# A graph layer on one Trainium2 core: a second column tile, counts of edges by TensorE, offsets loaded from the table itself, and four more rows of a tile from Sync

## The chip, the cores and the metric

The kernel runs on one core of a Trainium2 chip. The metric is the device time of one execution in microseconds (us). Each of the core's engines (PE for TensorE, DVE for VectorE, ACT for ScalarE, POOL for GpSimd, SP for SyncE) runs its own stream of instructions, in order; they wait for each other by semaphores. A small q behind an engine's name (SPq, ACTq) is its sequencer, which also issues DMAs.

## The reference

```python
h = maximum(layernorm(x), 0)                           # x: 12500 nodes x 64, fp32
msg = relu(concatenate([h[src], edge_attr], 1) @ W_pre + b_pre)   # 212500 edges x 128
z_sum = segment_sum(msg, dst); deg = segment_sum(1, dst)          # per node, edges sorted by dst
z = z_sum / maximum(deg, 1)
out = x + where(deg > 0, relu(z @ W_up + b_up) + h, h)
```

## The kernel before

**Chunks and bodies.** The edges are sorted by target and taken in chunks of 512, each four tiles of 128 edges, one edge on a partition (J = 4 tiles). There are 415 chunks and a tail of 20 edges. 15 chunks are done ahead of the loop, the other 400 in 20 bodies of 20 chunks; u = 0 to 19 is the chunk's place in its body. Body 0 is written out; the others are loops on every engine (body 1 of SP is written out too).

**A chunk.** A buffer `comb` (a ring of ten) takes per tile 128 edges x 128 numbers: h of the edge's source and its own edge_attr. PE transposes the four tiles (`turn`, L680), DVE copies the result out of PSUM (`evacuate`, L1019), PE multiplies by W_pre (`multiply`, L686), DVE takes the maximum with the negative bias (`message`, L1025). DVE makes a one-hot of targets within a window of 64 nodes (`one_hot`, L1012), and PE multiplies the messages of the chunk before by it (`sum_window`, L713), which gives 128 x 64 sums in PSUM. DVE adds them to `acc` (L1038). For the numbers of edges DVE reduces the one-hot over its four tiles (L1035), and adds the 128 x 64 partial counts to the second half of `acc` (L1040); a later matmul with `b_last` (L721) sums those over the 128 partitions.

**Who brings h.** Of the 80 tiles of a body:
- 76 are gathered by POOL, one indirect DMA for a tile (L518), from `h_table` in HBM.
- 3 are "row tiles", the last tile of the chunks u = 3, 10 and 17 (`ROW_U`). Their 128 rows of 256 bytes are fetched one DMA for each row (L313): the first 52 by SP (`ROW_SP`), the other 76 by ACT. The rows' offsets are read into registers by a load (TENSOR_LOAD, L305) of at most 28 at a time (`ROW_LOAD`); SP's loads are of 28 and 24, ACT's of 28, 28 and 20. They are read from `row_at`, a row in SBUF on partition 0, which SP fetches for every body from a table in HBM (`row_table`, L416), once SP and ACT have done with the one before.
- 1 is a "column tile", the last tile of u = 18 (`COL_U`). DVE copies its 128 columns, one each (L998), out of a transposed table of nodes in SBUF, 8 in each chunk from u = 2 to 17, with places from a load of 8 (L990) out of `col_at`, which SP fetches too (L424). A mask `col_half` (SP, L425) chooses the half (`choose_half`, L1004); PE multiplies the columns with W_pre's first half (`multiply_cols`, L694 to L698).

**What sets the order.** Each engine's order is the code's. SP loads the edge_attr of chunk n (L328) once PE has transposed chunk n - 10 (semaphore `turned`), then issues a part of its rows of a row tile, 4 to 12 with every chunk; the tile of u = 17 is fetched in u = 17 to 19 and in u = 0 to 2 of the next body, and behind the last body SP issues that remainder in one run. POOL's gathers and ACT's row tiles wait for `turned` of the same ring too. ACT does nothing else in the loop (L629 is its first instruction of a row tile's wait). PE waits in `turn` for the edges, the gathers, and for SP's and ACT's rows in a chunk with a row tile.

Of the kernel before, what the change touches and what calls it, by code (L numbers as in the profile page):

```python
# [5 lines left out]
def gnn_kernel(nc, x, src, dst, edge, W_pre, b_pre, W_up, b_up, out):  # L6
# [41 lines left out]
    ROW_SP = 52  # L48
# [23 lines left out]
    COL_U = (18,)  # L72
    COL_AT = (range(2, 18),)
    COL_AHEAD = (7,)
# [53 lines left out]
    row_table = nc.dram_tensor("row_table", [BODIES, ROW_TILES * P], i32)  # L128

    col_table = nc.dram_tensor("col_table", [BODIES, COL_TILES * P], i32)  # L130
# [4 lines left out]
    with ExitStack() as ctx:  # L135
# [3 lines left out]
        def sem(name):  # L139
# [52 lines left out]
            "i (r e) -> i r e", r=ROW_TILES + COL_TILES)  # L192
        row_off = sb("row_off", [BODIES, ROW_TILES, P], i32)
        row_at = [sb(f"row_at{r}", [1, P], i32) for r in range(ROW_TILES)]

        col, col_h, col_half = ([sb(f"{name}{c}", [P, P]) for c in range(COL_TILES)] for name in ("col", "col_h", "col_half"))
        col_at, w_twice = [sb(f"col_at{c}", [1, P], i32) for c in range(COL_TILES)], sb("w_twice", [P, F])
# [4 lines left out]
        deg_win = sb("deg_win", [P, WIN])  # L202
# [36 lines left out]
        ps_tail_t, ps_tail_m, ps_tail_w = bank[6][:, 0:TAIL], bank[6][0:TAIL, P:P + F], bank[6][:, 2 * P:2 * P + WIN]  # L239
        ps_n = bank[6]  # L240
# [22 lines left out]
        row_src_in, row_off_made, row_table_stored = sem("row_src_in"), sem("row_off_made"), sem("row_table_stored")  # L263
        row_at_in = [sem(f"row_at_in{r}") for r in range(ROW_TILES)]
        rows_by_sp, rows_by_act = ([sem(f"rows_by_{name}{r}") for r in range(ROW_TILES)] for name in ("sp", "act"))
        sp_rows_begun, act_rows_begun = sem("sp_rows_begun"), sem("act_rows_begun")
        idx_loads_begun, gathers_begun = sem("idx_loads_begun"), sem("gathers_begun")
        col_off_made, col_table_stored = sem("col_off_made"), sem("col_table_stored")
        col_at_in, cols_copied, col_h_made = ([sem(f"{name}{c}") for c in range(COL_TILES)]
                                              for name in ("col_at_in", "cols_copied", "col_h_made"))  # L270
        nodes_turned, nodes_swapped, w_twice_made = sem("nodes_turned"), sem("nodes_swapped"), sem("w_twice_made")
        cols_begun = sem("cols_begun")
        turned, evacuated, multiplied = sem("turned"), sem("evacuated"), sem("multiplied")
        msg_ready, onehot_ready, summed, added = sem("msg_ready"), sem("onehot_ready"), sem("summed"), sem("added")
        deg_summed, deg_added = sem("deg_summed"), sem("deg_added")
# [43 lines left out]
        def _(sp):  # L319
# [65 lines left out]
            sp.wait_ge(row_off_made, 2)  # L385
            sp.dma_start(row_table[:, :], row_off[:, :, :].rearrange("i r p -> i (r p)")).then_inc(row_table_stored, 16)
# [22 lines left out]
            def load_rows_at(i, r):  # L409

                if not isinstance(i, int) or i > 1:
                    sp.wait_ge(rows_by_sp[r], ROW_BY_SP * (i - 1))
                    sp.sem_inc(sp_rows_begun, 1)
                    sp.wait_ge(rows_by_act[r], ROW_BY_ACT * (i - 1))
                    sp.sem_inc(sp_rows_begun, 1)
                sp.dma_start(row_at[r][:, :], row_table[bass.ds(i, 1), r * P:(r + 1) * P]).then_inc(row_at_in[r], 16)  # L416

            def load_cols_at(i, c):

                if not isinstance(i, int) or i > 1:  # L420
                    sp.wait_ge(col_h_made[c], i - 1)
                    sp.sem_inc(sp_rows_begun, 1)
                own = slice(c * P, (c + 1) * P)
                sp.dma_start(col_at[c][:, :], col_table[bass.ds(i, 1), own]).then_inc(col_at_in[c], 16)  # L424
                sp.dma_start(col_half[c][:, :], half_table[bass.ds(i, 1), own].broadcast_to([P, P])).then_inc(col_at_in[c], 16)  # L425
# [794 lines left out]
```

## Time and profile before

| | |
|---|---|
| time, median of 3 runs | 2033.01 us (2032.86 to 2033.27) |
| the profiled execution's own time | 2033.03 us |
| its span, first to last instruction | 2031.2 us |
| PE, weight loads, DVE, ACT, POOL busy | 73%, 66%, 66%, 3%, 74% |
| granted TensorE clock, mean | 0.779 of full speed |
| loop (bodies 1 to 19) | from about 168 us to the end |

The busy shares leave out DMA issues and register work, which are all that ACT and SP do in the loop: an ACT that is 3% busy may still be issuing without pause. Between the span and the time lie 1.8 us.

### The profile page before, as it was taken

To read this page: it belongs to the slowest core of one execution; us is meant where nothing else is said; L and a number is where in the kernel's file an instruction comes from. 1 tells how busy PE (TensorE), PEld (TensorE's weight loads), DVE (VectorE), ACT (ScalarE), POOL (GpSimd) and SP (SyncE) were. 2 spreads that over 40 slices of the span, in tenths; PEclk is the share of its full clock that TensorE was granted. 3 is DMA by queue.
4 is the path that set the end of the run, shared out by engine and by line. 5 is a ranking of instruction groups with operands and counts; after the bars stand their busy time and mean duration, and the time that the engine had idled before them with its cause. 6 is when DMAs were issued, how large, how long until landed. Compare 5 with 4: busy or idle time off the path is not lost.

```text
span 2031.2 us, 52278 instructions
## 1 busy us (share of the span) xinstructions
PE 1488.8 (73%) x9085; PEld 1342.2 (66%) x9085; DVE 1347.4 (66%) x5462; ACT 65.3 (3%) x119; POOL 1504.6 (74%) x1593
## 2 busy tenths in 40 slices
PE   0786787778777777767767777878776777767777
PEld 0676677677766666666657666767666676666666
DVE  7775667666667666766667666757585756676666
ACT  6510000000000000000000000000000000000000
POOL 7777777777777777777777777777777777777772
PEclk9988767877778777878778777767696867787778
DMA  6333333333333333333332333333333333333330
GB/s 183 85 64 60 63 61 60 66 59 65 63 61 62 63 59 60 63 63 61 59 61 60 64 62 63 59 62 61 61 62 61 64 63 63 62 61 61 63 62 18
DMA packets 383319, 130.72 MB, mean 64 GB/s; under 512 B 353605, under 2 KB 356439, under 8 KB 382887
## 3 DMA queue, kind: packets, MB, share of 16 engines
q1 hardware_dynamic: 323586, 74.61, 17.5%
q0 software_dynamic: 50720, 52.01, 14.2%
q14 instruction: 335, 2.74, 0.4%
q10 hardware_dynamic: 8664, 1.13, 0.4%
q8 instruction: 14, 0.23, 0.0%
HBM read 121.12 MB, written 6.45 MB: 63 GB/s over the span
## 4 chain that ended last, share of the span: by engine, by line
ACTq 71%; issue 18%; PE 4%; DVE 3%; POOL 1%; ACT 1%; DVEq 1%; DMA 1%; SPq 0%; POOLq 0%
ACTq L313 56%; ACTq L305 15%; PE bank L686 2%; POOL comb L518 1%; PE bank L713 1%; ACT nodes L583 1%; DVE stats L849 1%; DVE msg L1025 0%; PE bank L680 0%; DVEq L1029 0%; DVE col L998 0%; DMA nodes<-in_x_dram 0%; DVE comb_t L1019 0%; DMA comb<-h_table 0%; DVEq L990 0%
## 5 line engine op out<-in xcount | busy, mean ns | idle before, releaser
L518 POOL DMA_INDIRECT comb<-h_table,src_idx x1524 | 1444.8, 948 | 465.2 <-issue 453.3
L686 PE MATMUL bank<-w_pre,comb_t 128*128 128x128 f32 x3168 | 586.0, 342 | 162.5 <-DVE comb_t L1019 124.0
L686 PEld LDWEIGHTS bank<-w_pre,comb_t 128*128 128x128 f32 x3168 | 507.9, 243 | 193.2 <-DVE comb_t L1019 149.0
L713 PEld LDWEIGHTS bank<-onehot,msg 128*128 128x128 f32 x3320 | 517.1, 237 | 166.8 <-DVE msg L1025 150.9
L713 PE MATMUL bank<-onehot,msg 128*128 128x64 f32 x3320 | 559.5, 324 | 86.5 <-DVE msg L1025 84.9
L680 PE MATMUL bank<-ident,comb 128*128 128x128 f32 x1660 | 339.1, 342 | 227.9 <-DMA comb<-h_table,src_idx 85.7
L680 PEld LDWEIGHTS bank<-ident,comb 128*128 128x128 f32 x1660 | 255.9, 179 | 251.3 <-issue 219.3
L1025 DVE TENSOR_TENSOR msg<-bank,b_neg 128x512 f32<-128x512 f32 x415 | 285.4, 688 | 198.8 <-PE bank L686 154.4
L1019 DVE COPY comb_t<-bank 128x512 f32<-128x512 f32 x400 | 273.3, 683 | 178.5 <-PE bank L680 177.3
L1035 DVE TENSOR_REDUCE deg_win<-onehot 128x64 f32<-128x256 f32 x415 | 247.1, 595 | 196.0 <-issue 192.5
L1012 DVE TENSOR_TENSOR onehot<-bank,rel_cols 128x256 f32<-128x256 f32 x415 | 172.3, 415 | 47.4 <-issue 46.1
L998 DVE COPY col<-nodes 128x1 f32 x2432 | 176.1, 144 | 0.0
L1038 DVE TENSOR_TENSOR acc<-acc,bank 128x64 f32 x415 | 88.1, 212 | 27.9 <-PE bank L713 27.9
L1040 DVE TENSOR_TENSOR acc<-acc,deg_win 128x64 f32 x415 | 94.4, 228 | 9.9 <-issue 2.8
L694 PE MATMUL bank<-w_pre,comb_t 128*128 128x128 f32 x114 | 28.2, 411 | 40.1 <-DVE comb_t L1019 40.1
L721 PE MATMUL bank<-b_last,sums 128*75 128x65 f32 x320 | 51.4, 256 | 0.0
L720 PE MATMUL bank<-w_up,sums 128*75 128x65 f32 x320 | 51.3, 256 | 0.0
L694 PEld LDWEIGHTS bank<-w_pre,comb_t 128*128 128x128 f32 x114 | 22.9, 292 | 42.8 <-DVE comb_t L1019 42.8
L518 POOL DMA_INDIRECT comb<-in_x_dram,first_idx x40 | 38.9, 973 | 13.9 <-issue 11.9
L720 PEld LDWEIGHTS bank<-w_up,sums 128*75 128x75 f32 x320 | 43.0, 173 | 0.0
L721 PEld LDWEIGHTS bank<-b_last,sums 128*75 128x75 f32 x320 | 40.8, 173 | 0.0
L518 POOL DMA_INDIRECT comb<-h_table,first_idx x20 | 19.0, 952 | 8.8 <-issue 5.5
(129 smaller groups left out, 305.7 us busy)
## 6 DMA issues: line engine op xcount, KB each, us to landing
comb<-h_table ACTq DMA_DIRECT2D x4332, 0.2 KB
comb<-in_edge_attr_dram SPq DMA_DIRECT2D x415, 128.0 KB
comb<-h_table SPq DMA_DIRECT2D x2964, 0.2 KB
comb<-h_table,src_idx POOLq DMA_INDIRECT x1524
x_part<-in_x_dram SPq DMA_DIRECT2D x40, 75.0 KB
h_part<-h_table SPq DMA_DIRECT2D x40, 75.0 KB
out_dram<-res SPq DMA_DIRECT2D x40, 75.0 KB
nodes<-in_x_dram SPq DMA_DIRECT2D x3, 768.0 KB, 9.8
```

Source lines behind the costliest of these rows:

```text
L305: offsets = nc.values_load_multi_w_load_instructions(row_at[r][0:1, first:past], engines=[kind], min_val=0, max_val=(N - 1) * D * 4, skip_ ...
L313: eng.dma_start(comb[slot][p:p + 1, ROW_J, 0:D].bitcast(mybir.dt.uint8), h_bytes[bass.ds(offsets[p], D * 4)].rearrange("(a b) -> a b", a=1 ...
L518: pool.indirect_dma_start(out=comb[k][:, j, 0:D], out_offset=None, in_=table[:, :], in_offset=bass.IndirectOffsetOnAxis(ap=index[:, j:j + ...
L680: last = pe.transpose(ps_t[k % 2][:, j * P:(j + 1) * P], comb[k][:, j, :], ident[:, :])
L686: last = pe.matmul(ps_m[k % 2][:, j * F:(j + 1) * F], comb_t[k % 2][:, j, :], w_pre[:, :], start=True, stop=True)
L713: last = pe.matmul(ps_w[k % 2][:, 0:WIN], msg[k % 2][:, j, :], onehot[k % U][:, j, :], start=(j == 0), stop=(j == J - 1))
L998: copied = dve.tensor_copy(col[c][:, e:e + 1], node_cols[:, bass.ds(place, 1)])
L1012: dve.tensor_tensor(onehot[k % U][:, :, :], ps_iota.unsqueeze(1).broadcast_to([P, J, WIN]), rel.unsqueeze(2).broadcast_to([P, J, WIN]), AL ...
L1019: dve.tensor_copy(comb_t[k % 2][:, :, :], ps_t[k % 2][:, :].rearrange("p (j e) -> p j e", j=J)).then_inc(evacuated, 1)
L1025: dve.tensor_tensor(msg[k % 2][:, :, :], ps_m[k % 2][:, :].rearrange("p (j f) -> p j f", j=J), b_neg[:, :].unsqueeze(1).broadcast_to([P, J ...
L1035: dve.tensor_reduce(deg_win[:, :], onehot[k % U][:, :, :].rearrange("p j w -> p w j"), AX.X, ALU.add).then_inc(deg_summed, 1)
L1040: dve.tensor_tensor(deg, deg, deg_win[:, :], ALU.add).then_inc(deg_added, 1)
```

## The change

- **Columns.** Two column tiles, u = 11 and 18. DVE copies 16 columns per chunk, u = 0 to 7 for the first tile and 8 to 15 for the second: 8 places are loaded and copied before the chunk's `add_window`, and 8 behind its `message`. 256 columns in a body instead of 128. POOL gathers 75 tiles in a body instead of 76.
- **Counts.** The new `count_window` multiplies a column of ones by the one-hot on PE, four matmuls a chunk between `turn` of chunk n and the sums of chunk n - 1, into 1 x 64 of PSUM beside the sums. DVE adds sums and counts in one operation of 128 x 2 x 64; the reduction and the second addition are gone. The bases of the windows are loaded up to 4 at a time, and DVE's order within a chunk is another.
- **Offsets.** SP, ACT and DVE load offsets and places straight from the tables in SBUF (`row_off`, `col_off`, one body to a partition) at partition i. The tables in HBM, `row_at`, `col_at`, their DMAs and their waits are gone; `col_half` is fetched for each of the two column tiles.
- **Rows.** `ROW_SP` is 56: 168 rows in a body by SP instead of 156, 216 by ACT instead of 228. By the planner's rules SP's loads become 28, 24, 24, 8, 24, 24, 8, 28 (eight instead of six), and ACT's 28, 28 and 16.

```diff
-    ROW_SP = 52
+    ROW_SP = 56
...
-    COL_U = (18,)
-    COL_AT = (range(2, 18),)
-    COL_AHEAD = (7,)
+    COL_U = (11, 18)
+    COL_AT = (range(0, 8), range(8, 16))
+    COL_AHEAD = (1, 8)
...
-        def load_offsets(kind, r, first, past):
+        def load_offsets(kind, i, r, first, past):
...
-                row_at[r][0:1, first:past], engines=[kind], min_val=0, max_val=(N - 1) * D * 4,
-                skip_runtime_bounds_check_because="the sources are nodes")[1]
+                bass.at_runtime_partition(row_off[0:1, r, first:past], i), engines=[kind], min_val=0,
+                max_val=(N - 1) * D * 4, skip_runtime_bounds_check_because="the sources are nodes")[1]
...
-                sp.dma_start(row_at[r][:, :], row_table[bass.ds(i, 1), r * P:(r + 1) * P]).then_inc(row_at_in[r], 16)
...
-                sp.dma_start(col_at[c][:, :], col_table[bass.ds(i, 1), own]).then_inc(col_at_in[c], 16)
...
+            def count_window(n, k):
+
                 pe.wait_ge(onehot_ready, n + 1)
                 if not isinstance(n, int) or n >= 2:
                     pe.wait_ge(added, n - 1)
                 for j in range(J):
...
+                    pe.matmul(ps_w[k % 2][0:1, WIN:2 * WIN], ones[:, :], onehot[k % U][:, j, :],
+                              start=(j == 0), stop=(j == J - 1))
...
-                dve.tensor_reduce(deg_win[:, :], onehot[k % U][:, :, :].rearrange("p j w -> p w j"), AX.X, ALU.add
-                                  ).then_inc(deg_summed, 1)
                 dve.wait_ge(summed, n + 1)
-                dve.tensor_tensor(z, z, ps_w[k % 2][:, 0:WIN], ALU.add).then_inc(added, 1)
-                dve.wait_ge(deg_summed, n + 1)
-                dve.tensor_tensor(deg, deg, deg_win[:, :], ALU.add).then_inc(deg_added, 1)
+                dve.tensor_tensor(own, own, ps_w[k % 2][:, 0:2 * WIN].rearrange("p (c w) -> p c w", c=2), ALU.add
+                                  ).then_inc(added, 1)
...
                 for u in range(SC):
                     n, k = SC * i + (FIRST + u), FIRST + u
-                    one_hot(n, k)
-                    if with_cols and u in COL_U:
-                        choose_half(i, COL_U.index(u))
+                    evacuate(n, k)
...
+                    columns = load_places(i, u, 0) if with_cols else []
+                    if u + 1 < SC:
+                        one_hot(n + 1, k + 1)
...
+                    copy_columns(columns)
+                    add_window(n - 1, k - 1, bases[u])
+                    if with_cols and u in COL_U:
+                        choose_half(i, COL_U.index(u))
                     message(n, k)
                     for part in range(1, COL_PART // COL_LOAD if with_cols else 0):
-                        columns += load_places(i, u, part)
-                    copy_columns(columns)
+                        copy_columns(load_places(i, u, part))
```

SP at the start of a body of its loop, from the load of indices (L324 before, L321 after) to the first rows of the body. Before:

```order
L324 DMA src_idx<-in_src_dram 128x10x4
L412 ISA
L414 REGISTER_ALU [waits rows_by_sp0]
L416 ISA [waits rows_by_act0]
L416 DMA row_at<-row_table 1x128
L381 ISA
L328 ISA [waits turned]
L328 DMA comb<-in_edge_attr_dram 128x4x64
L305 TENSOR_LOAD row_at
L313 DMA comb<-h_table 1x256 x8
```

The same place in the changed kernel (L325 loads edges, L302 offsets, L310 is a row):

```order
L321 DMA src_idx<-in_src_dram 128x10x4
L378 ISA
L325 ISA [waits turned]
L325 DMA comb<-in_edge_attr_dram 128x4x64
L302 ISA
L302 TENSOR_LOAD row_off
L310 DMA comb<-h_table 1x256 x8
```

The fetch of `row_at` with its two waits is gone, and an instruction that makes the partition's address has come ahead of the load.

PE in one chunk of its loop, u = 9, from the transposition to the multiplication. Before:

```order
L680 MATMUL bank<-ident,comb 128x128 [waits h_in4,edge_in4]
L680 MATMUL bank<-ident,comb 128x128 x3
L713 MATMUL bank<-onehot,msg 128x64 [waits added,onehot_ready,msg_ready]
L713 MATMUL bank<-onehot,msg 128x64 x3
L684 REGISTER_ALU
L686 MATMUL bank<-w_pre,comb_t 128x128 [waits evacuated]
```

And in the changed kernel (L655 transposes, L661 multiplies, L685 sums):

```order
L655 MATMUL bank<-ident,comb 128x128 [waits h_in4,edge_in4]
L655 MATMUL bank<-ident,comb 128x128 x3
L691 REGISTER_ALU
L695 MATMUL bank<-onehot,ones 1x64 [waits added,onehot_ready]
L695 MATMUL bank<-onehot,ones 1x64 x3
L685 MATMUL bank<-onehot,msg 128x64 [waits msg_ready]
L685 MATMUL bank<-onehot,msg 128x64 x3
L661 MATMUL bank<-w_pre,comb_t 128x128 [waits evacuated]
```

Four matmuls with the column of ones (L695) stand ahead of the four sums, and have taken over the sums' waits for the one-hot and for the addition of two chunks before.

## Rows read from the trace of the kernel before

**Rows 1.** The page's chain that ended last, by line.
```profile
ACTq L313 56%; ACTq L305 15%; PE bank L686 2%; POOL comb L518 1%; PE bank L713 1%; ACT nodes L583 1%; DVE stats L849 1%; DVE msg L1025 0%; PE bank L680 0%; DVEq L1029 0%; DVE col L998 0%; DMA nodes<-in_x_dram 0%; DVE comb_t L1019 0%; DMA comb<-h_table 0%; DVEq L990 0%
```

**Rows 2.** ACT's lines; count: shortest/median/longest ns, first to last start in us.
```profile
L629 ACTq ALU_OP  x19: 38/38/43, 168.5 to 1913.9; - x19
...
L305 ACTq TENSOR_LOAD <-row_at x171: 1520/1898/2172, 168.6 to 1999.2; - x171
...
L313 ACTq DMA_DIRECT2D comb<-h_table x4332: 213/214/703, 170.7 to 2007.2; - x197
```

**Rows 3.** POOL's gathers by form, columns as above; then its wait (us, times, longest).
```profile
L518 POOL DMA_INDIRECT comb<-h_table,src_idx x1524: 940/944/1227, 84.0 to 1992.7; - x191
...
L518 POOL DMA_INDIRECT comb<-h_table,first_idx x20: 938/944/1111, 57.7 to 81.6; - x20
...
POOL comb L518 <- PE bank L680: 11.3, 37, 0.3
```

**Rows 4.** Timeline of SP, one body; columns: start, us, engine and line.
```profile
1116.24 0.42 SPq L324 DMA_DIRECT2D src_idx<-in_src_dram  x1
...
1117.75 0.62 SPq L328 DMA_DIRECT2D comb<-in_edge_attr_dram  x1
1120.62 2.53 SPq L313 DMA_DIRECT2D comb<-h_table  x8
...
1142.58 2.64 SPq L313 DMA_DIRECT2D comb<-h_table  x8
1145.57 0.23 SPq L416 DMA_DIRECT2D row_at<-row_table  x1
1146.05 0.55 SPq L328 DMA_DIRECT2D comb<-in_edge_attr_dram  x1
1146.69 2.66 SPq L313 DMA_DIRECT2D comb<-h_table  x8
1149.61 0.55 SPq L328 DMA_DIRECT2D comb<-in_edge_attr_dram  x1
1152.17 2.49 SPq L313 DMA_DIRECT2D comb<-h_table  x8
1154.92 0.23 SPq L424 DMA_DIRECT2D col_at<-col_table  x1
1155.23 0.37 SPq L425 DMA_DIRECT2D col_half<-half_table  x1
1155.86 0.55 SPq L328 DMA_DIRECT2D comb<-in_edge_attr_dram  x1
...
1209.07 0.42 SPq L324 DMA_DIRECT2D src_idx<-in_src_dram  x1
```

**Rows 5.** Loads into registers by DVE (8 numbers) and SP (28 or 24).
```profile
L990 DVEq TENSOR_LOAD <-col_at x304: 597/603/800, 202.2 to 2009.3; - x152
...
L305 SPq TENSOR_LOAD <-row_at x114: 1785/1928/2131, 156.8 to 1981.0; - x114
```

**Rows 6.** Timeline of SP: rows of u = 19, body 1, and the last of all.
```profile
237.11 2.64 SPq L313 DMA_DIRECT2D comb<-h_table  x8
...
1978.11 15.06 SPq L313 DMA_DIRECT2D comb<-h_table  x36
```

**Rows 7.** Granted clock; two windows: one chunk with columns, two chunks without.
```profile
core 0: 2031.2 us, clock 0.779
...
1012.29:1015.78 3.49, 2.70 (x22) 2.33 (x22) 2.97 (x16) 0.00 (x0) 2.59 (x3) 1.00 0.17 33
1068.87:1077.83 8.96, 8.95 (x41) 8.55 (x41) 4.60 (x11) 0.00 (x0) 6.69 (x8) 0.50 0.28 56
```
Behind the length stand the busy us of PE, weight loads, DVE, ACT and POOL, then the granted clock, DMA share and GB/s.

**Rows 8.** DVE within that first window, and PE's matmul with one column of weights.
```profile
1013.47 0.60 DVE L1035 TENSOR_REDUCE deg_win<-onehot 128x64 f32<-128x256 f32 x1 [0.49 <-issue]
...
1014.96 0.57 DVE L998 COPY col<-nodes 128x1 f32 x8
...
L664 PE MATMUL bank<-ident,base_f x5: 295/343/347, 12.1 to 12.6; 83*1 83x83 f32 x5
```

More of the change, by code:

```diff
@@ L193, in gnn_kernel @@
         row_off = sb("row_off", [BODIES, ROW_TILES, P], i32)
-        row_at = [sb(f"row_at{r}", [1, P], i32) for r in range(ROW_TILES)]
         col, col_h, col_half = ([sb(f"{name}{c}", [P, P]) for c in range(COL_TILES)] for name in ("col", "col_h", "col_half"))
-        col_at, w_twice = [sb(f"col_at{c}", [1, P], i32) for c in range(COL_TILES)], sb("w_twice", [P, F])
+        w_twice = sb("w_twice", [P, F])
         col_off, own_half = sb("col_off", [BODIES, COL_TILES * P], i32), sb("own_half", [P, 1])
@@ L446, in load_body @@
                     for u in range(t * U, (t + 1) * U):
-                        if not first:
-                            for r in range(ROW_TILES):
-                                if u == max(ROW_U[r] - 4, 0):
-                                    load_rows_at(i, r)
                         load_next_edges(SC * i + (FIRST + u), (U + u) % RING)
@@ L708, in sum_window @@
                 pe.wait_ge(msg_ready, n + 1)
+                for j in range(J):
+                    last = pe.matmul(ps_w[k % 2][:, 0:WIN], msg[k % 2][:, j, :], onehot[k % U][:, j, :],
+                                     start=(j == 0), stop=(j == J - 1))
+                last.then_inc(summed, 1)
+            def count_window(n, k):
                 pe.wait_ge(onehot_ready, n + 1)
@@ L712, in sum_window, with project @@
                 for j in range(J):
-                    last = pe.matmul(ps_w[k % 2][:, 0:WIN], msg[k % 2][:, j, :], onehot[k % U][:, j, :],
-                                     start=(j == 0), stop=(j == J - 1))
-                last.then_inc(summed, 1)
-            def project(own, p, s, ps=ps_f):
+                    pe.matmul(ps_w[k % 2][0:1, WIN:2 * WIN], ones[:, :], onehot[k % U][:, j, :],
+                              start=(j == 0), stop=(j == J - 1))
+            def project(own, p, s, ps=ps_f, rows=1):
                 for q in range(s):
@@ L720, in project @@
                     pe.matmul(o, own[:, 0, q, :], w_up[:, :], start=True, stop=False)
-                    last = pe.matmul(o, own[:, 1, q, :], b_last[:, :], start=False, stop=True)
+                    last = pe.matmul(o, own[0:rows, 1, q, :], b_last[0:rows, :], start=False, stop=True)
                 last.then_inc(projected, 1)
@@ L823, in _ @@
                     pe.wait_ge(upd_made, b + (LOOP_FIN + 2))
-                    project(groups_of_sums(sums, NP, 2), NP, 2)
+                    project(groups_of_sums(sums, NP, 2), NP, 2, rows=P)
             with pe.Else():
@@ L945, in _ @@
                                 ).then_inc(rel_cols_done, 1)
+            dve.wait_ge(rel_cols_done, 4)
+            for b in bank[4:6]:
+                last = dve.tensor_copy(b[:, WIN:2 * WIN], zeros[:, 0:1].broadcast_to([P, WIN]))
+            last.then_inc(counts_clear, 1)
             pair_statistics(1)
@@ L985, in load_places @@
                     if u in at:
-                        if u == at[0] and part == 0:
-                            dve.wait_ge(col_at_in[c], 32 * i)
-                            dve.sem_inc(cols_begun, 1)
                         first = COL_PART * (u - at[0]) + COL_LOAD * part
                         places = nc.values_load_multi_w_load_instructions(
-                            col_at[c][0:1, first:first + COL_LOAD], engines=[mybir.EngineType.DVE], min_val=0,
-                            max_val=PAIRS_OF_ROWS * P - 1, skip_runtime_bounds_check_because="the sources are nodes")[1]
+                            bass.at_runtime_partition(col_off[0:1, c * P + first:c * P + first + COL_LOAD], i),
+                            engines=[mybir.EngineType.DVE], min_val=0, max_val=PAIRS_OF_ROWS * P - 1,
+                            skip_runtime_bounds_check_because="the sources are nodes")[1]
                         return [(c, e, place) for e, place in zip(range(first, first + COL_LOAD), places)]
```

90 lines of the change are left out of this document (39 added, 51 removed).

## The prediction

> **What bounds the kernel now.** I read the chain that ended last first: 71% of it are ACT's row DMAs and its loads of offsets [rows 1], although ACT is 3% busy. Its own lines say why: the first instruction of its loop's body (three tiles) starts at 168.5 and, 18 bodies later, at 1913.9 us, so a body takes 1745.4 / 18 = 96.97 us, and no wait ends any of its idle time [rows 2]. ACT issues without pause: 228 rows and 9 loads a body. Its last row goes out at 2007.2 [rows 2]; from there the last chunks, the tail and the last nodes take 24.0 us to the span's end at 2031.2.
>
> Two issuers stand close behind. POOL starts 1524 gathers from 84.0 to 1992.7, 1.2533 us apart, and waits for PE only 11.3 us in all [rows 3]: 76 x 1.2533 = 95.25 us a body. SP's last-chunk rows start at 237.11 in body 1 and 1978.11 in body 19 [rows 6], 96.72 us a body, but a body in which it waited for nothing ran from 1116.24 to 1209.07 [rows 4], 92.83 us: some 4 us of its body are waits for PE. PE and DVE come last. A chunk with columns takes 3.49 us at the full granted clock, where DVE is busy 2.97 of it, and two chunks take 8.96 us at half the clock, where PE is busy 8.95 [rows 7]. So DVE sets the pace at 2.4 GHz and PE at 1.2, and the mean grant is 0.779 [rows 7], 44% of the time at the low level.
>
> **The change, part by part.**
>
> ACT gives 12 rows a body away. Without its loads (six near 1.90, three at 1.52 [rows 2]) a row is worth at most (96.97 - 16.0) / 228 = 0.355 us; 12 x 0.35 = 4.2. Its third load shrinks from 20 to 16 numbers: (1.90 - 1.52) / 8 = 0.05 per number, 0.6 in three loads. The address of a partition adds some 0.4. ACT comes to 96.97 - 4.2 - 0.6 + 0.4, about 92.6 us.
>
> POOL gives one gather away: 75 x 1.2533 = 94.0 us.
>
> SP takes the rows, and this sum decides. I start from the 92.83 us body.
> - The three fetches of `row_at`. From the end of a run of rows (1142.58 + 2.64 = 1145.22) to the next edge load (1146.05) are 0.83 us with the fetch, against 0.26 without one (1149.35 to 1149.61) [rows 4]: 3 x 0.57 = -1.7. Their waits, three instructions of some 0.07: -0.2. On the other side of the queue nobody loses by it, since SP no longer waits there for ACT's rows of the body before.
> - `col_at` goes (1154.92 to 1155.23, -0.31), a second `col_half` comes (1155.23 to 1155.86, +0.63) [rows 4]: +0.3.
> - Loads. From the end of an edge load to the first row are 2.25 us with a load of 28 (1118.37 to 1120.62), 2.01 with one of 24 (1150.16 to 1152.17), 0.09 without [rows 4]. The six of before cost 3 x 2.15 + 3 x 1.92 = 12.2. The eight of after are two of 28, four of 24 and two of 8. No load of 8 by SP is in the trace: by the slope of 0.06 a number it is 0.95; it can't well be under DVE's 0.60 for 8 numbers [rows 5], nor over 1.92. With 0.95 they cost 4.3 + 7.7 + 1.9 = 13.9: +1.7, with bounds of +1.0 and +3.6. The run behind a load is 0.14 shorter than another (2.49 to 2.53 against 2.64 to 2.66 [rows 4]), two more of them: -0.3.
> - Addresses: two loads of the partition's number and six additions, at 0.04 (ACT's register operation [rows 2]) to 0.1: +0.6.
> - Rows: 8 in 2.49 to 2.66 [rows 4] is 0.31 to 0.33 each, and at most ACT's 0.355: 12 x 0.32 = +3.8, up to +4.3.
>
> The sum is 92.8 - 1.9 + 0.3 + 1.7 - 0.3 + 0.6 + 3.8 = 97.0 us, 96.2 with all lower bounds and 99.7 with all upper ones. That is as much as ACT's body now: the bound goes from ACT to SP.
>
> For loads of a few numbers the Trainium skill ("DMA: Bandwidth & Descriptors", section "Latency and other measured facts") gives a floor of about 0.6 us. The trace agrees for DVE's 0.597 [rows 5]; with this price for SP's load of 8 its sum would be 96.3.
>
> DVE loses a reduction of 0.60 us a chunk, and gets, in 16 of 20 chunks, another load of 8 places (0.60 [rows 5]) and another 8 copies (0.57) [rows 8]. The single addition is twice as wide, and one instruction fewer; I take them as equal. A chunk with columns goes from 3.49 to some 4.05 us, one without is set by PE: about 80 us a body at the full clock (16 x 4.05 + 4 x 3.2 = 78).
>
> PE gets four fp32 matmuls with one column of weights, two records each. The nearest row is L664, five within 0.5 us with 83 moving numbers [rows 8]: 0.125 each, about 0.10 for 64. At the low clock, where PE is full, 8 of these on 4.48 us give at most 5.3 a chunk, and not under 4.48 if they hide in the weight loads; 5.0, 100 us a body. In the mean of 44% at the low level PE and DVE need 0.56 x 80 + 0.44 x 100 = 89 us. They lie under SP's 97 then, and this is the cover of all that is added to them.
>
> The end. SP's body of 97.0 begins in step as before: 237.1 + 18 x 97.0 = 1983.1 for the last run, which is now 40 rows with a load inside (15.06 us for 36 before [rows 6]; +1.3): 1999.5. As behind ACT's last row now, 24.0 us are left: a span of 2023.5. The profiled execution before had 1.8 us around its 2031.2 and at 2033.03 it stands at the median (2033.01), so the time is **2025 us**. One us of SP's body is 18 us of this.
>
> **The rivals.**
>
> *POOL is the bound.* If SP's items fall near their lower bounds (below 95.5, say with rows and loads that overlap), POOL's 94.0 is next. Its last gather moves from 1992.7 to 1992.7 - 19 x 1.25 = 1969, the end a little less, as the chunks behind it are no faster: about 1988 us. For it speaks that ACT and DVE have the room; against it that it needs 1.5 us less than my sum, and my lower bounds reach 96.2.
>
> *PE and DVE are the bound: slower.* The pipeline through the chunk (transpose, evacuate, count, sum, add, message) has few buffers. `count_window` now waits for the addition of two chunks before, ahead of the sums, and DVE's 16 columns stand between messages and the next evacuation. If over 60 to 85% of chunks run at the low clock (100 to 107 us a body against 80), or if waits add 15%, a body needs 98 to 99 us, and 18 x 1.7 over SP's 97.0 makes 2055 us. For it speaks that PE was full in the low window [rows 7], and that it gets yet more work, which keeps no promise of the higher clock; against it the 4 us a body that SP, POOL and PE's wait for data leave open now.
>
> *Column copies hold up POOL: slower.* A gather could be stretched by DVE's copies, of which there are 128 more. If POOL stood still for all their 128 x 0.072 = 9.2 us, its body would be 103 us and the time 2033 + 19 x 6.3, about 2150. The Trainium skill ("SBUF — State Buffer", section "SBUF: two separate sides") states it: an fp32 copy from SBUF to SBUF on VectorE locks GpSimd out of a shared port, so that it cannot write its descriptors. The trace speaks against it here: before any column was copied 20 gathers started 23.9 / 19 = 1.258 us apart with a median of 944 ns, and with copies 1.253 and 944 [rows 3].
>
> *No change in effect.* SP's sum is, within its errors, ACT's 96.97 of now. At 97.2 to 97.7 a body the time is that of before.
>
> **How the numbers follow.** SP as the bound has 0.64. It covers 96.2 to 98, most likely 2010 to 2040; from no change (0.2%, 4 us, is about what a measurement of this kernel can tell) it differs below 97.2 (0.40 of the 0.64), lies within up to 97.7 (0.15), and is slower beyond (0.09). POOL as the bound has 0.14, faster. PE and DVE have 0.14, slower; the copies 0.03, slower. For an end that hardly moves, whatever bounds it (ACT's rows still late, say), 0.05 is left, of which 0.03 is no change and 0.02 faster. Together: faster 0.40 + 0.14 + 0.02 = 0.56, the same 0.18, slower 0.26. The range of 1996 to 2046 leaves out most of POOL's case and of the slower two.
>
> **What would show it.** Right: SP's edge loads (L325) wait for `turned` almost nowhere, and SP's body is 97 us; ACT now waits for `turned` at the start of a tile (92.6 us of own work), and POOL's gathers too, in the later bodies; PE's waits in `turn` end with SP's rows; SP's loads of 8 stand near 0.95 us and its rows at 0.32; gathers still have a median of 944 ns; the reduction is gone from DVE; the counts are 0.05 us apart at the full clock, 0.10 at half. Wrong: SP still waits some us a body for `turned`. If then POOL does not wait, it is POOL's case; if POOL waits as well and PE or DVE has no idle time, theirs. A mean clock well under 0.779 would point to the latter, gathers over 1 us to the copies. A load at a partition that is found at run time might cost more than one on partition 0; then SP's sum is too low, and ACT's and DVE's too.

## The result: slower by 1%, with SP's body as forecast and both ends of the run longer

The changed kernel takes 2053.43 us (median of 4 runs, 2051.0 to 2054.58) against 2032.93 before (2032.86 to 2033.27). The ratio on record is 1.0106, with a 95% interval of 1.0093 to 1.0119; the two medians alone give 1.0101. Forecast were 2025 us, with 1996 to 2046 as the range. The profiled execution has a span of 2051.7 us.

The page of the changed kernel: the span, the busy row, and the chain that ended last, by engine and by line.

```profile
span 2051.7 us, 62024 instructions
PE 1621.9 (79%) x12445; PEld 1394.9 (68%) x12445; DVE 1458.4 (71%) x7085; ACT 65.3 (3%) x120; POOL 1486.0 (72%) x1574
...
SPq 31%; issue 19%; PE 17%; DVE 11%; ACTq 9%; DVEq 7%; POOL 3%; DMA 2%; ACT 1%; POOLq 0%
SPq L310 18%; ACTq L310 7%; SPq L302 5%; PE bank L661 5%; DVEq L976 5%; SPq L325 5%; PE bank L685 5%; DVE col L985 4%; POOL comb L495 3%; PE bank L695 2%; ACTq L302 2%; PE bank L655 2%; DMA h_part<-h_table 1%; PE bank L703 1%; ACT nodes L560 1%
```

ACT's 71% of [rows 1] have become 9%. SP leads now, but with 31% only: PE and DVE stand in the chain with 28%. Several engines are close to each other here, and the chain goes over from one to the next at short waits; so the bodies are read from SP's own rows and waits, and PE and DVE at the start and at the end.

First the loop. SP's waits from 200 to 2000 us, then its timeline: the runs of rows that answer to [rows 6], and one load of 8 numbers near the end.

```profile
SPq L325 <- PE bank L655: 3.1, 5, 1.5
```

```profile
249.50 3.91 SPq L310 DMA_DIRECT2D comb<-h_table  x12
...
1985.80 0.55 SPq L325 DMA_DIRECT2D comb<-in_edge_attr_dram  x1
1987.46 2.52 SPq L310 DMA_DIRECT2D comb<-h_table  x8
...
1999.91 15.77 SPq L310 DMA_DIRECT2D comb<-h_table  x40
2015.74 0.35 SPq L386 DMA_DIRECT2D x_part<-in_x_dram  x1
```

SP waits for PE 3.1 us in all, so its own instructions fill its body: (1999.91 - 249.50) / 18 = 97.24 us, where 97.0 were forecast. Between the edge load and the first row a load of 8 takes 1987.46 - 1986.35 - 0.09 = 1.02 us, where 0.95 was taken. So the sum for SP's body, which was to decide, held. But SP's run in body 1 starts at 249.50 and not at 237.1, and from SP's last row to the end of the span are 36 us and not 24.0. These two places hold nearly all of the miss: 12.4 at the start, 4.3 in 18 bodies, -0.6 in the last run and 12.0 at the end make 28.1, and 2051.7 less the forecast span of 2023.5 is 28.2.

**The start.** DVE and PE of the changed kernel in two of the 15 chunks ahead of the loop (start, us, engine, line, count; idle time before, and what ended it).

```profile
101.10 0.69 DVE L1014 TENSOR_TENSOR msg<-bank,b_neg 128x512 f32<-128x512 f32 x1 [0.49 <-PE bank L661]
101.71 0.41 DVE L1001 TENSOR_TENSOR onehot<-bank,rel_cols 128x256 f32<-128x256 f32 x1
104.03 0.29 DVE L1029 TENSOR_TENSOR acc<-acc,bank 128x128 f32 x1 [1.90 <-PE bank L685]
```

```profile
100.90 0.60 PE L655 MATMUL bank<-ident,comb 128*128 128x128 f32 x4
102.18 0.61 PE L695 MATMUL bank<-onehot,ones 128*1 128x64 f32 x8 [0.68 <-DVE onehot L1001]
102.72 1.11 PE L685 MATMUL bank<-onehot,msg 128*128 128x64 f32 x8
103.66 1.11 PE L661 MATMUL bank<-w_pre,comb_t 128*128 128x128 f32 x8
104.61 0.60 PE L655 MATMUL bank<-ident,comb 128*128 128x128 f32 x4
```

Ahead of the loop DVE makes a chunk's one-hot only behind the message of the chunk before (101.71 behind 101.10). PE's counts of this chunk wait for it, and the sums of the chunk before, whose message is as good as there, stand queued behind the counts. So a multiplication, a message, a one-hot, the counts, the sums and the next multiplication follow one upon the other: 3.71 us a chunk, where the kernel before took some 2.9. It is dearer still in chunks 1 to 4. There DVE makes statistics for later chunks between the message and the one-hot, the counts wait 2.7 to 3.1 us in three of the four, and the four take 30.8 us instead of 18.4:

```profile
72.95 1.01 PE L695 MATMUL bank<-onehot,ones 128*1 128x64 f32 x8 [3.05 <-DVE onehot L1001]
```

PE enters body 0 at 123.13, and before at 101.94: 12.4 of these 21 us come from the four chunks, 8.3 from the ten behind them.

**The end.** PE around the last chunk with a row tile (u = 17 of body 19), and windows of a chunk with 16 columns, of body 10, and of body 19 up to u = 17; the columns as in [rows 7].

```profile
2032.42 0.34 PE L703 MATMUL bank<-b_last,sums 1*75 1x65 f32 x2
2032.69 0.66 PE L655 MATMUL bank<-ident,comb 128*128 128x128 f32 x4
```

```profile
1098.63:1102.43 3.80, 3.23 (x30) 2.77 (x29) 3.58 (x21) 0.00 (x0) 2.88 (x4) 1.00 0.29 62
1080.89:1169.58 88.69, 74.75 (x597) 64.08 (x597) 69.30 (x349) 0.00 (x0) 63.16 (x67) 0.93 0.31 61
1947.56:2032.69 85.13, 71.17 (x511) 61.16 (x511) 63.99 (x334) 0.00 (x0) 45.47 (x48) 0.82 0.23 47
```

SP's last row is out at 2015.7, and PE comes to it at 2032.69 without waiting: it is 17 us behind. From 1947.56 on no wait of PE or DVE ends with a DMA: they run at their own pace, 85 us for 17 chunks. At the full clock DVE is what fills a chunk, as its rows show:

```profile
1096.89 0.69 DVE L1008 COPY comb_t<-bank 128x512 f32<-128x512 f32 x1
1097.74 0.42 DVE L1001 TENSOR_TENSOR onehot<-bank,rel_cols 128x256 f32<-128x256 f32 x1 [0.16 <-issue]
1098.08 0.73 DVE L985 COPY col<-nodes 128x1 f32 x8
1098.86 0.29 DVE L1029 TENSOR_TENSOR acc<-acc,bank 128x128 f32 x1
1099.06 0.68 DVE L1014 TENSOR_TENSOR msg<-bank,b_neg 128x512 f32<-128x512 f32 x1
1099.71 0.96 DVE L985 COPY col<-nodes 128x1 f32 x8
1100.69 0.69 DVE L1008 COPY comb_t<-bank 128x512 f32<-128x512 f32 x1
```

The two runs of 8 copies are 1.69 us of the 3.80. Seventeen such chunks are 65 us. The other 20 lie mainly in chunks at the low level of the clock (from 2008.99 to 2014.50, 5.51 us, the grant is 0.50 and PE is busy throughout), in a wait of 2.9 us for a one-hot at the start of the body, and in the projections of finished nodes.

In the kernel before, PE came to its chunk 1.4 us behind ACT's last row (2007.2 [rows 2]), and had stood idle just before:

```profile
2008.61 0.65 PE L680 MATMUL bank<-ident,comb 128*128 128x128 f32 x4 [1.29 <-issue]
```

The view names no releaser for the 1.29 us; that PE waited for this row is inferred from the order. From PE's start on this chunk to the end are 22.6 us there and 19.0 in the changed kernel. So the 12.0 us are the lag of PE behind the last row, 15.6 us more than before, less 3.6 us of a shorter rest.

### The profile page after: what moved, and what is told of

It is laid out like the page before. It is cut to its first block, busy times and chain, and to the rows that moved or that the text cites. A ratio compares the mean times of both kernels' runs of the same rounds, so it can differ in the third digit from the quotient of the medians.

```text
span 2051.7 us, 62024 instructions
## 1 busy us (share of the span) xinstructions
PE 1621.9 (79%) x12445; PEld 1394.9 (68%) x12445; DVE 1458.4 (71%) x7085; ACT 65.3 (3%) x120; POOL 1486.0 (72%) x1574
## 4 chain that ended last, share of the span: by engine, by line
SPq 31%; issue 19%; PE 17%; DVE 11%; ACTq 9%; DVEq 7%; POOL 3%; DMA 2%; ACT 1%; POOLq 0%
SPq L310 18%; ACTq L310 7%; SPq L302 5%; PE bank L661 5%; DVEq L976 5%; SPq L325 5%; PE bank L685 5%; DVE col L985 4%; POOL comb L495 3%; PE bank L695 2%; ACTq L302 2%; PE bank L655 2%; DMA h_part<-h_table 1%; PE bank L703 1%; ACT nodes L560 1%
## 5 line engine op out<-in xcount | busy, mean ns | idle before, releaser
L661 PE MATMUL bank<-w_pre,comb_t 128*128 128x128 f32 x3016 | 492.5, 314 | 127.7 <-DVE comb_t L1008 122.3
L985 DVE COPY col<-nodes 128x1 f32 x4864 | 517.8, 151 | 30.8 <-issue 21.3
L661 PEld LDWEIGHTS bank<-w_pre,comb_t 128*128 128x128 f32 x3016 | 423.2, 217 | 160.5 <-DVE comb_t L1008 154.2
L685 PE MATMUL bank<-onehot,msg 128*128 128x64 f32 x3320 | 512.0, 303 | 0.0
L685 PEld LDWEIGHTS bank<-onehot,msg 128*128 128x128 f32 x3320 | 452.1, 212 | 55.8 <-issue 15.4
L695 PE MATMUL bank<-onehot,ones 128*1 128x64 f32 x3320 | 282.9, 235 | 180.3 <-DVE onehot L1001 96.7
L695 PEld LDWEIGHTS bank<-onehot,ones 128*1 128x1 f32 x3320 | 203.9, 89 | 273.7 <-issue 248.4
L655 PE MATMUL bank<-ident,comb 128*128 128x128 f32 x1660 | 292.2, 306 | 23.3 <-DMA comb<-h_table 12.9
L655 PEld LDWEIGHTS bank<-ident,comb 128*128 128x128 f32 x1660 | 228.2, 161 | 28.1 <-issue 15.8
L1029 DVE TENSOR_TENSOR acc<-acc,bank 128x128 f32 x415 | 119.3, 288 | 139.8 <-PE bank L685 120.7
L703 PE MATMUL bank<-b_last,sums 1*75 1x65 f32 x320 | 56.8, 259 | 0.0
L1054 DVE TENSOR_TENSOR xh<-x_part,h_part 75x256 f32<-75x256 f32 x40 | 16.6, 416 | 37.4 <-DMA h_part<-h_table 37.4
L669 PE MATMUL bank<-w_pre,comb_t 128*128 128x128 f32 x228 | 35.8, 295 | 8.1 <-DVE comb_t L1008 7.6
```

The costliest lines, as they stand in the source:

```text
L655: last = pe.transpose(ps_t[k % 2][:, j * P:(j + 1) * P], comb[k][:, j, :], ident[:, :])
L661: last = pe.matmul(ps_m[k % 2][:, j * F:(j + 1) * F], comb_t[k % 2][:, j, :], w_pre[:, :], start=True, stop=True)
L685: last = pe.matmul(ps_w[k % 2][:, 0:WIN], msg[k % 2][:, j, :], onehot[k % U][:, j, :], start=(j == 0), stop=(j == J - 1))
L695: pe.matmul(ps_w[k % 2][0:1, WIN:2 * WIN], ones[:, :], onehot[k % U][:, j, :], start=(j == 0), stop=(j == J - 1))
L985: copied = dve.tensor_copy(col[c][:, e:e + 1], node_cols[:, bass.ds(place, 1)])
L1029: dve.tensor_tensor(own, own, ps_w[k % 2][:, 0:2 * WIN].rearrange("p (c w) -> p c w", c=2), ALU.add).then_inc(added, 1)
```

## The experiments

Three theories stood against each other. **SP**: SP's own instructions set the bodies, and the rest was lost at the two ends. **Pipeline** (a rival of the forecast, which had named 2055 us): PE and DVE need some 97 us a body themselves. **Last row**: the end stands at a fixed distance behind the last row, as the forecast had it.

**1. The counts ahead of the loop** beside their sums:

```diff
                 turn(n, n % RING, n // RING + 1)
-                if n == 0:
-                    pe.wait_ge(counts_clear, 1)
-                count_window(n, n)
                 if n >= 1:
+                    if n == 1:
+                        pe.wait_ge(counts_clear, 1)
+                    count_window(n - 1, n - 1)
                     sum_window(n - 1, n - 1)
...
+            count_window(FIRST - 1, FIRST - 1)
```

> The changed kernel, with the counts of the 15 chunks ahead of the loop moved on PE: those of chunk n - 1 just before the sums of chunk n - 1, instead of those of chunk n before them. The loop is untouched. In the changed kernel PE begins body 0 at 123.1 us (101.9 before), since each count there waits for a one-hot that DVE makes only behind the message of the chunk before. If SP's own 97.2 us a body set the rest, body 0 starts near 102 again, SP's run of u = 19 in body 1 near 238 instead of 249.5, and the time is about 2041 us. If PE and DVE set the bodies, body 1 starts some 9 us earlier, and the time is about 2044. If the late start is made up for later anyway, 2053.

Measured: 2039.66 us (2034.08 to 2046.98, 7 runs; ratio 1.0037, 1.0016 to 1.0057), 13.8 us less than the changed kernel. The profiled run is the fastest of the seven (2034.08). PE in the same chunks as above:

```profile
84.17 0.60 PE L655 MATMUL bank<-ident,comb 128*128 128x128 f32 x4
84.70 0.61 PE L695 MATMUL bank<-onehot,ones 128*1 128x64 f32 x8
85.23 1.10 PE L685 MATMUL bank<-onehot,msg 128*128 128x64 f32 x8
86.18 1.11 PE L661 MATMUL bank<-w_pre,comb_t 128*128 128x128 f32 x8
87.12 0.60 PE L655 MATMUL bank<-ident,comb 128*128 128x128 f32 x4
```

2.95 us a chunk instead of 3.71, with no wait for the one-hot. Body 0 starts at 102.54, and SP's run in body 1 at 236.77, where the forecast had it: 12.7 us earlier, close to the 13.8 of the time. (This run is faster than the median also at its end, which stands 26.9 us behind SP's last row; more on this in experiment 6.) The four matmuls themselves are cheap, 0.54 us a chunk at the full clock; their place in PE's order was what cost.

**2. The parts of finished nodes** (x and h, which DVE waits for in `finish`) loaded five chunks earlier by SP:

```diff
                     elif t == 0:
                         store_result(2 * i - 2, 0)
-                        load_next_part(2 * i - 1, 1)
-                    elif t == 2:
-                        if not first:
-                            store_result(2 * i - 1, 1)
-                        load_next_part(2 * i, 0)
+                    elif t == 2 and not first:
+                        store_result(2 * i - 1, 1)
+                    elif t == 1:
+                        load_next_part(2 * i, 0)
+                    elif t == 3:
+                        load_next_part(2 * i + 1, 1)
...
-            load_next_part(LOOP_FIN - 1, 1)
```

> The changed kernel, with SP's loads of the x and h parts for the finished nodes issued five chunks earlier (behind u = 9 and u = 19 instead of behind u = 14 and u = 4 of the next body). SP does the same work. Theory SP: SP's own instructions set 97.2 us a body, and PE and DVE are held about 6 chunks behind it because DVE waits for these parts; then the bodies stay at 97.2, PE comes closer to SP, the 36 us from SP's last row to the end shrink to some 25, and the time is about 2042 us. Theory pipeline: PE and DVE need 97 us a body by themselves, and the parts are no limit: 2053 us.

Measured: 2053.11 us (2049.92 to 2053.85): nothing gained. In the changed kernel DVE waits 37.4 us for these parts (first row below); with the parts earlier that wait is gone, and PE waits 61.0 us for rows in its place (second row; 12.9 in the changed kernel).

```profile
DVE xh L1054 <- DMA h_part<-h_table: 37.4, 12, 5.6
```

```profile
PE bank L655 <- DMA comb<-h_table: 61.0, 22, 7.9
```

The time is the one that Pipeline asked for, but its sign is not there: PE and DVE do not run at their own pace, they wait, only elsewhere. So the parts were one of the places at which a late SP holds the others; take it away, and the next holds them. In this profile the end stands 30 us behind SP's last row instead of 36, but SP's bodies from the eleventh on are 97.7 us instead of 97.3, which takes it back. Why they are 0.4 us longer stays open.

**3. Loads of up to 32 by SP**, so that a tile needs two loads instead of three:

```diff
-    ROW_LOAD = 28
+    ROW_LOAD, SP_LOAD = 28, 32
...
-                    loaded = end = max(c for c in cuts[q + 1:most + 1] if c - cuts[q] <= ROW_LOAD)
+                    loaded = end = max(c for c in cuts[q + 1:most + 1] if c - cuts[q] <= SP_LOAD)
```

> The changed kernel, with SP's loads of offsets of up to 32 instead of 28: 28, 32, 24, 32, 24, 28, so six instead of eight, without the two of 8. A load of 8 takes SP 1.0 us, 8 more numbers in a load some 0.5: about 0.8 us a body less for SP. Theory SP: 96.4 us a body, and 18 x 0.8 off the end: about 2039 us. Theory pipeline (PE and DVE need 97 us themselves): 2053 us, and SP waits 0.8 us more a body for PE.

Measured: 2040.47 us (2038.21 to 2045.54). The starts of SP's rows in bodies 11 to 18 lie 96.74 us apart (97.34 in the changed kernel), 0.6 us less; 0.8 were expected. Over all 18 bodies it is 0.3, as SP now waits 9.1 us for PE instead of 3.1: 6 us of the profiled run's 11 come from the bodies, and 5 from the end, which stands 31 us behind SP's last row instead of 36. So the time follows SP, which speaks against Pipeline; that PE and DVE can go well under 97 us a body is shown by experiment 11, with 94.7.

**4. 52 rows again** (`ROW_SP = 52`), all else as changed.

> The changed kernel with 52 rows of a tile from SP, as before the change, and 76 from ACT. SP's body comes to about 92 us, ACT's to 92.6 + 4.2, some 96.8. Theory SP: ACT is the bound then, with its first tile late as in the changed kernel (186.9 us) and its last row near 2021; 24 us behind it the end: about 2047 us, with SP waiting 5 us a body for PE. Theory pipeline: 2053 us, and ACT waits too. If POOL, PE and DVE were the limit at some 94 to 95 us, ACT would wait and the time be about 2030.

Measured: 2053.78 us (2051.35 to 2055.71), not 2047. ACT's rows:

```profile
L310 ACTq DMA_DIRECT2D comb<-h_table x4332: 213/214/695, 186.6 to 2024.5; - x197
```

ACT is the bound again, with bodies of 97.0 us, as before (96.97): to take away the waits for `row_at` and to add the instructions for the address comes out even. It starts 16 us later than in [rows 2] (186.6 for 170.7), and ends 17 later. SP waits 113 us for PE. The time is the same as with 56 rows by chance, from another engine.

**5. SP's last 28 rows held back**, until PE is at u = 13:

```diff
+            sp.wait_ge(turned, CHUNKS - 6)
             for u in range(ROW_U[0]):
                 rows_part(BODIES, u)
```

> The changed kernel, with SP made to wait, ahead of its last 28 rows, until PE has transposed the chunk u = 13 of the last body. In the changed kernel SP's last row is out at 2015.5 us, and PE, without waiting for it, comes to the chunk that needs it at 2032.7. With the wait SP's last row is out near 2028. Theory lag: in the last body SP only sprints ahead, and PE and DVE come behind at their own pace, so the end does not move: 2053 us. Theory of the forecast (the end stands at a fixed distance behind the last row): 12 us later, 2065.

Measured: 2049.32 us (2045.01 to 2055.02): no later. SP's last rows, and PE at the chunk that needs them:

```profile
2013.56 8.97 SPq L310 DMA_DIRECT2D comb<-h_table  x28
```

```profile
2029.17 0.66 PE L656 MATMUL bank<-ident,comb 128*128 128x128 f32 x4
```

The last row is out at 2022.5 instead of 2015.7, 7 us later and not the 12 meant, and PE comes to it at 2029.17 at its own pace. Last row falls: in the last body SP's remainder of rows is one run without edge loads, out before PE and DVE need it.

**6. One column tile**, u = 18 as before, the rest as changed:

```diff
-    COL_U = (11, 18)
-    COL_AT = (range(0, 8), range(8, 16))
-    COL_AHEAD = (1, 8)
+    COL_U = (18,)
+    COL_AT = (range(2, 18),)
+    COL_AHEAD = (7,)
```

> The changed kernel with one column tile (u = 18, 8 columns in each chunk from u = 2 to 17, as before the change), so 76 gathers a body. Counts on PE, direct loads and 56 rows stay. SP fetches one mask less: some 0.6 us off its 97.3. A chunk with columns should take DVE about 3.2 us instead of 3.8. Theory SP with lag at the end: 18 x 0.6 = 11 us by SP, and the last body's 16 chunks 0.5 us shorter each, 8 us: about 2034 us. If POOL's 95.3 us or the columns themselves were what holds the bodies, SP would wait and the time be either 2053 or under 2025.

Measured: 2030.54 us (2027.43 to 2034.15, 10 runs; ratio 0.9995, 0.9985 to 1.0004), 23 us less than with two. SP's last run, and PE at its chunk:

```profile
1989.25 15.55 SPq L310 DMA_DIRECT2D comb<-h_table  x40
2004.86 0.35 SPq L386 DMA_DIRECT2D x_part<-in_x_dram  x1
```

```profile
2008.72 0.66 PE L655 MATMUL bank<-ident,comb 128*128 128x128 f32 x4
```

SP is 11 us earlier at the end, and PE is 4 us behind SP's last row instead of 17. The 17 chunks of the last body take 71.8 us instead of 85.1. So the second column tile made most of the lag; it takes one gather from POOL, which was no bound. But 17 us are not a fixed figure. In the profiles of the other kernels with two column tiles in which SP sets the bodies, PE is 8.5 us behind (experiment 1, where the granted clock of the 17 chunks was 0.96 against 0.82 in the changed kernel), 10.9 (2), 12.0 (3) and 12.9 (8); with one it is 3.9 here and 3.6 in experiment 7.

**7. The rows alone** on the kernel before (`ROW_SP = 56`, nothing else).

> The kernel before with 56 rows of a tile by SP and nothing else of the change. SP: 93.0 + 1.7 for two loads more + 4.2 for 12 rows - 0.3 = 98.6 us a body, ACT 92.3, POOL 95.3. Theory SP: SP is the bound with 1.3 us more than in the changed kernel, so without the direct loads the rows alone make it slower than before: 237 + 18 x 98.6 + 16 = 2028 for SP's last row, and some 25 to 30 us behind it the end: about 2055 us.

Measured: 2063.07 us (2058.68 to 2066.65; ratio 1.0154, 1.0137 to 1.0170), slower than the whole change. SP's wait from 200 to 2010 us, and its runs of u = 19 in body 1 and at the end:

```profile
SPq L328 <- PE bank L680: 8.8, 8, 2.3
```

```profile
236.75 4.00 SPq L313 DMA_DIRECT2D comb<-h_table  x12
...
2015.75 15.28 SPq L313 DMA_DIRECT2D comb<-h_table  x40
```

(2015.75 - 236.75) / 18 = 98.8 us a body by SP, 98.6 expected; the other edits save SP 1.6 of it. The time is 8 us above the expected one. Here too PE is only 4 us behind SP's last row (2034.64 against 2031.0).

**8. Counts beside their sums in the loop too** (`count_window(n - 1, k - 1)` instead of `count_window(n, k)`, on top of the first experiment).

> As the first experiment, and in the loop too the counts of chunk n - 1 stand just ahead of the sums of chunk n - 1, so that PE no longer waits, between transposing chunk n and the sums, for the one-hot of chunk n and the addition of chunk n - 2 (131 us of waits in all in the changed kernel). Theory SP: the bodies stay at SP's 97.3, only the last one is shorter: 2033 to 2040 us (2040 for the first experiment). If the order of the counts held the bodies, several us a body less: under 2020 with SP waiting for PE.

Measured: 2041.54 us (2041.02 to 2045.78), as the first experiment within the spread of its runs. In the loop PE's waits in the counts cost nothing while SP holds everybody.

**9 and 10. 54 rows by SP**, with the edits of the first and third experiment, and with and without that of the second; the rows are cut in steps of 2 instead of 4, since 54 is no multiple of 4.

> The changed kernel with the counts ahead of the loop moved as in the first experiment, the parts loaded five chunks earlier as in the second, SP's loads of up to 32 as in the third, and 54 rows of a tile by SP, 74 by ACT. SP: 97.3 - 0.6 - 6 x 0.35 = 94.6 us a body; ACT: between 92.6 with 72 rows and 97.1 with 76, 94.8; POOL 94.0. Theory SP: the bodies come to about 95 us, and with 2040 us for the first experiment alone 18 x 2.4 = 43 us go: about 1997 us. If PE and DVE can't keep up with that (their pace in the last body was 85 us for 17 chunks, 100 for 20), about 2030.

> As the kernel with all three, but the parts are loaded where the changed kernel loads them. SP 94.6 us a body. If the place of the parts only decides how far PE stays behind SP, the bodies are the same and the end 3 to 6 us later than with all three: 2000 to 2003 us. If it decides nothing, as the second experiment's time says, the two are equal.

Measured: 2617.28 us both (2615.84 to 2618.83, and 2615.66 to 2618.48), 600 us off. The trace tells why: the loads of offsets by ACT and SP (shortest/median/longest ns), without the second edit.

```profile
L302 ACTq TENSOR_LOAD <-row_off x171: 4047/6222/6757, 168.6 to 2582.5; - x171
L302 SPq TENSOR_LOAD <-row_off x114: 2235/3898/6228, 157.5 to 2548.7; - x114
```

The changed kernel's:

```profile
L302 ACTq TENSOR_LOAD <-row_off x171: 1224/1917/2157, 186.9 to 2007.0; - x171
L302 SPq TENSOR_LOAD <-row_off x152: 899/1832/2162, 177.7 to 2004.7; - x152
```

ACT's loads now begin at 54, 82 and 110, each 2 above a multiple of 4, and those of 28 numbers take 6.3 us, the one of 18 numbers 4.2. Of SP's, those that begin at 0 take 2.3 us (26 numbers) and 2.5 (30), those that begin at 30 or 26 take 5.3 (24) and 6.1 (28). So it is not the length but the start. Nine loads a body then take ACT 6 x 6.3 + 3 x 4.2 = 50 us instead of 6 x 1.95 + 3 x 1.26 = 15.5. ACT is the bound, with 127.7 us a body where 94.8 were expected: 590 us in 18 bodies.

**11 and 12. 56, 52 and 56 rows** of the three row tiles by SP, with the edits of the first and third experiment; the last with one column tile besides:

```diff
-    ROW_SP = 56
+    ROW_SP = (56, 52, 56)
...
-                for first in range(ROW_SP, P, ROW_LOAD):
+                for first in range(ROW_SP[r], P, ROW_LOAD):
...
```

> The changed kernel with the counts ahead of the loop moved as in the first experiment, SP's loads of up to 32, and 56, 52 and 56 rows of the three row tiles by SP (164 in a body, every load begins at a multiple of 4). In the kernels with 54 rows every load that began 2 above a multiple of 4 took 4.0 to 6.5 us; if that was the start and nothing else, all loads are back near 2 us. Theory SP: SP 97.3 - 0.6 - 4 x 0.35 = 95.3 us a body, ACT 92.6 + 1.5 = 94.1, POOL 94.0; against 2040 us for the first experiment 18 x 2.0 = 36 us less, with part of it lost where PE and DVE, at some 95 us a body, are the next: 2005 to 2020 us.

> As the kernel with 56, 52 and 56 rows, with one column tile instead of two. SP 0.6 us less, 94.7 us a body, but POOL's 76 gathers need 95.3. DVE has 128 copies a body less, and the last body is shorter (22.5 us behind SP's last row in the kernel with one column tile, 36 in the changed kernel). POOL sets the bodies: last gather near 1975, time 1995 to 2010 us, so less than with two column tiles if PE and DVE are what comes next there, more if POOL's gather is worth its 1.25 us a body.

Measured: 2000.52 us with two column tiles (1997.38 to 2010.62; ratio 0.9838, 0.9822 to 0.9855), 2007.67 with one (2007.13 to 2009.09; ratio 0.9878, 0.9861 to 0.9894). The loads of the first of them are back:

```profile
L303 ACTq TENSOR_LOAD <-row_off x171: 1229/1917/2248, 169.8 to 1967.2; - x171
L303 SPq TENSOR_LOAD <-row_off x114: 1793/2046/2343, 158.1 to 1960.7; - x114
```

SP's bodies are 94.7 us from the eleventh on, ACT's 94.5. Now that both are under POOL's 95.3 with 76 gathers, the second column tile pays: 7 us between the medians, though one of its five runs, the profiled one, took 2010.62. With one, PE waits 235 us for gathers between 200 and 1960 us, with two 14. The kernel with two is the fastest of the study, and SP, ACT and POOL are now within 1 us a body: POOL's 1505 gathers stand 1.2534 us apart from first to last, its own pace of [rows 3], which makes 94.0 us.

## Why the prediction was wrong

**What held.** ACT's row work was the bound before; with 12 rows less, ACT came to 92.4 to 93.2 us in its first five bodies (92.6 forecast). POOL's 75 gathers came to 93.7 to 94.3 in bodies 1 to 8 (94.0 forecast). SP's body came to 97.24 (97.0): its load of 8 was 1.02 us (0.95), and its rows are 0.35 us apart in the mean instead of 0.32, 0.4 us for twelve. The bound went from ACT to SP, as the sum had it, and SP's 97.24 is no less than ACT's 96.97 before. So the loop gave nothing. The forecast gain of 8 us lay wholly in the end: SP's last row was to be out at 1999.5, where ACT's was at 2007.4, with the same 24.0 us behind it.

**The step that failed first: "SP's body of 97.0 begins in step as before".** The matmuls of the counts were costed in the loop only, where SP covers them. In the 15 chunks ahead of the loop nothing does: PE and DVE set the pace there, and the counts' wait for a one-hot put the whole chain in series. The prediction has no term for this stretch. PE came 21 us late to body 0 (123.13 for 101.94), and SP 12.4 us late to its run, since body 0 makes up for a part. Shown by experiment 1.

**The step that failed second: "As behind ACT's last row now, 24.0 us are left".** That distance was measured on an engine that paced the end: ACT's last row and PE's use of it. SP's last run is a sprint without edge loads, [rows 6] had it already 14 us ahead of ACT's last row in the kernel before (1993.2 and 2007.2), and behind it PE and DVE need their own time. Experiment 5 shows that the row does not set the end; 6 and 7 show that PE stays 4 us behind with one column tile, and the profiles with two have 8.5 to 17. That the chunks come to 3.80 us with 16 columns had been forecast (4.05), but it was set against SP's 97 us a body, and not against the end, where no SP is left to hide it. The cover in the loop, too, was thinner than 97 less the forecast 89. One of the signs of a right forecast is missing: PE waits 12.9 us in all for SP's and ACT's rows, and DVE 37.4 for parts, where 18 bodies of 8 us would be 144. By these waits PE and DVE need some 97.2 - 50.3 / 18 = 94.4 us a body (an estimate); body 10, at whose start all ten buffers were loaded, took 88.69. One cost had no term at all: the change cuts the second matmul of a projection to one row, and a projection of eight matmuls takes PE 2.1 us instead of 1.1, twice a body.

**The rivals.** *POOL as the bound* needed an SP below 95.5, which it became only in experiments 11 and 12; its 1988 us does not follow from its own terms, since 24 us off 2033 are 2009. *No change in effect* was right on the loop. *PE and DVE as the bound* named 2055 us, and 2053 were measured, but that is luck: its sign was to be a clock well under 0.779, and the clock rose to 0.885; SP waited 3.1 us; and experiment 11 has bodies of 94.7 us with the same work on PE and DVE. They are the limit ahead of the loop and in the last body, for which the rival had no term. *Copies that hold up POOL* fell. These are the gathers of the changed kernel, with 256 copies a body:

```profile
L495 POOL DMA_INDIRECT comb<-h_table,src_idx x1505: 938/944/1176, 87.5 to 2006.7; - x189
```

The median is 944 ns, as in [rows 3]. The Trainium skill ("SBUF — State Buffer", section "SBUF: two separate sides") says that an fp32 copy between places in SBUF on VectorE locks GpSimd out of descriptor writing; with these copies of one column the gathers show nothing of it, neither in the median nor in POOL's 94 us a body.

**The sums.** With the lower and the upper price of the addresses too, SP's bounds come to 96.0 and 99.6 us, where the prediction has 96.2 and 99.7; it changes nothing.

## What to carry to other kernels

A stage that is covered in a loop is not covered ahead of it and behind it: cost an added operation, and every wait that it puts ahead of another, in each stage by itself (experiment 1). The distance from an engine's last instruction to the end belongs to that engine while it paces the end; when another becomes the bound, ask anew who comes behind it and how fast. Once several engines stand within 3% of each other, moving work from one to the next gains nothing until the sum on the new one is under the old bound: the rows alone cost 29 us (experiment 7), and the whole change gained 33 once the counts ahead of the loop, SP's loads and the rows of each tile were put right (experiment 11).

## What the runs showed of the hardware

- A load of numbers into registers depends on where it starts. For 28 numbers that begin at a multiple of 4 ACT takes 1.95 us and SP 2.1 (changed kernel), for 28 that begin 2 above one 6.3 and 6.1, about 0.22 us a number (experiments 9 and 10). Starts 1 or 3 above were not tried.
- SP loads 8 numbers in 0.92 us where DVE takes 0.60 [rows 5]. The Trainium skill ("DMA: Bandwidth & Descriptors", section "Latency and other measured facts") gives such a load a floor of about 0.6 us. DVE's loads of 8 stand there and SP's above, but DVE's loads of a single number (L1029 in the kernel before) took 0.31 us. So 0.6 is no floor in this trace, and the agreement that the prediction states holds for loads of 8 alone.
- Matmuls of one row saved nothing where they alternate with matmuls of 128 rows. At the full clock the records of a projection (two for each matmul) stand 0.067 us apart before, where both its matmuls have 128 rows, and 0.132 in the changed kernel, where every second matmul has one row. The reason is not shown.
- The granted clock, in the mean of the run, was 0.779 before, 0.791 with the rows alone (experiment 7), 0.833 with all but the second column tile (6) and 0.885 with the whole change. Waits of PE for data do not explain it: between 200 and 2010 us PE waits 141 us for rows and gathers before, 158 in experiment 6 and 13 in the changed kernel. Which part of the edits raises the clock was not taken apart further.
